# New order of every engine's list in the last two stages of a sparse-attention kernel

**Trace summary.** How to read it: one execution, slowest core, us unless ns; L and a number is a source line. 1 busy time by engine, 2 the same in 40 slices (tenths; PEclk the granted TensorE clock), 3 DMA queues, 4 the chain that set the end, 5 groups by cost and what they waited for, 6 DMA issues and landing times. The chain is left out here.

```text
span 1211.4 us, 32222 instructions
## 1 busy us (share of the span) xinstructions
PE 913.1 (75%) x13863; PEld 558.7 (46%) x13892; DVE 637.5 (53%) x1271; ACT 550.0 (45%) x1570; POOL 270.2 (22%) x192
## 2 busy tenths in 40 slices
PE   3788877766698887657678898765668889777674
PEld 2253453654335354445433536354543534635453
DVE  2635975534163896433436399552424459754342
ACT  1265563334446565333335546533343655643334
POOL 0332620111041470010113165011103326301110
PEclk9999997988799998978779999888888999978787
DMA  7010103210010012311001000131000101022100
GB/s 277 1 32 9 23 20 69 50 38 5 6 29 3 10 23 37 78 32 29 5 5 32 1 18 15 36 86 32 22 6 3 32 9 23 20 51 57 39 5 6
DMA packets 80157, 38.65 MB, mean 32 GB/s; under 512 B 70864, under 2 KB 74960, under 8 KB 79696
## 3 DMA queue, kind: packets, MB, share of 16 engines
q1 hardware_dynamic: 80016, 36.60, 12.4%
HBM read 25.97 MB, written 1.18 MB: 22 GB/s over the span
## 5 line engine op out<-in xcount | busy, mean ns | idle before, releaser
L1496 PE MATMUL PS<-onehot,CX 128*32 128x256 bf16 x3840 | 142.4, 307 | 30.7 <-DVE onehot L1823 18.0
L1696 POOL TENSOR_TENSOR SC<-SC,jrec 128x1024 f32<-128x1024 f32 x24 | 46.4, 1953 | 463.3 <-DVE jrec L1845 463.3
L1496 PEld LDWEIGHTS PS<-onehot,CX 128*32 128x32 bf16 x3840 | 110.7, 108 | 56.0 <-issue 41.9
L1835 DVE TENSOR_TENSOR KA<-PS,consts 128x256 f32<-128x256 f32 x64 | 27.0, 422 | 181.5 <-PE PS L1496 115.5
L1717 ACT ACTIVATE KC<-PS 128x256 f32<-128x256 f32 x64 | 24.4, 386 | 173.0 <-PE PS L1496 172.8
L1823 DVE TENSOR_SCALAR onehot<-idxb,consts 128x1024 bf16<-128x1024 f16 x160 | 92.1, 627 | 17.8 <-DMA idxb<-idx_scratch 11.9
L761 ACT ACTIVATE S<-PS,nmax 128x128 f32<-128x128 f32 x256 | 89.8, 396 | 6.2 <-DVE nmax L1004 6.2
L1577 PE MATMUL PS<-OT,mo 128*128 128x128 f32 x64 | 17.1, 414 | 90.6 <-ACT OT L1751 90.6
L1725 ACT ACTIVATE SC<-PS,jbias 128x256 f32<-128x256 f32 x128 | 58.6, 485 | 50.5 <-DVE jbias L1841 50.5
L675 POOL TENSOR_TENSOR S<-S,rrec 128x1024 f32<-128x1024 f32 x32 | 61.0, 1905 | 79.4 <-DVE rrec L1009 79.4
L413 PE MATMUL PS<-hT,wts 128*128 128x512 f32 x128 | 72.3, 648 | 5.1 <-ACT hT L739 4.0
(11 more groups left out here) (228 smaller groups left out, 1936.5 us busy)
## 6 DMA issues: line engine op xcount, KB each, us to landing
idxb<-idx_scratch SPq DMA_DIRECT2D x64, 256.0 KB, 3.8
v<-v SPq DMA_DIRECT2D x56, 128.0 KB, 2.3
wts<-weights_dram SPq DMA_DIRECT2D x1, 2560.0 KB, 19.4
consts<-consts_dram SPq DMA_DIRECT2D x1, 2291.5 KB, 8.4
qs<-qa SPq DMA_DIRECT2D x32, 64.0 KB, 2.3
x_next<-x_dram SPq DMA_DIRECT2D x4, 256.0 KB, 5.0
out<-o_sb SPq DMA_DIRECT2D x16, 64.0 KB, 1.5
wts<-weights_dram SPq DMA_DIRECT2D x1, 682.0 KB, 10.4
```

Source lines behind the costliest of these rows:

```text
L1496: last = mm(bank[quarter(q), kind * 256:(kind + 1) * 256].rearrange("p (n t) -> p n t", t=16), k.CX[:, j, part, kind * 32:(kind + 1) * 32] ...
L1696: nc.gpsimd.tensor_tensor(part, part, scale.unsqueeze(2).broadcast_to([P, 4, COLS]), ALU.mult).then_inc(a.jnormed.sem, 1)
```

**Timings so far.**

- median of 3 runs: 1217.86 us (1214.5 to 1217.96)
- profiled execution: 1213.2 us, span 1211.4 us
- granted TensorE clock, mean: 0.905
- TensorE matmul busy: 913.1 us (75%)
- VectorE busy: 637.5 us (53%)
- ScalarE busy: 550.0 us (45%)
- GpSimd busy: 270.2 us (22%)
- second batch: bridge starts, attend starts: 461.5 us, 489.2 us
- last batch: last maxima, end of span: 1185.0 us, 1211.4 us
- 8 filler matmuls ahead of the last transposes, last batch: 2.3 us

**Computes.**

```python
xn = layernorm(x)
idx = top_k(where(causal, -inf, where(local, inf, I)), 96)
key_c, value, key_r = (c_kv @ W_uk)[idx], (c_kv @ W_uv)[idx], pope((xn @ W_kr)[idx])
scores = (q_c . key_c + q_r . key_r) * scale
s = softmax(scores) @ value @ W_out
g = silu(ffn(xn))          # two layers: window attention, then gelu-gated MLP
out = x + s * g
```

**Modification.** No operation is added or taken out; the lists at the end of each engine's program in `bridge` and `attend` are put in a new order. The first two tiles and the ends of the lists, and the bridge:

```diff
@@ bridge, tensor @@
             rope_queries(0)
             centre()
+            variance()
             rope_queries(1)
-            variance()
@@ bridge, scalar @@
+            shift_x1()
             exp_ln_table()
-            shift_x1()
             magnitude(0)
+            square_centred()
             exponential(0)
-            square_centred()
...
+            gelu(0)
             keep_content(0)
-            gelu(0)
@@ bridge, vector @@
             softplus(0)
-            turn_rope(0)
-            sum_rope(0)
             norm_hidden()
             local_products(0)
-            local_sums(0)
+            turn_rope(0)
+            hidden(0)
+            sum_rope(0)
             softplus(1)
+            hidden(1)
             turn_rope(1)
             sum_rope(1)
-            hidden(0)
+            local_sums(0)
+            hidden(2)
             local_products(1)
+            add_hidden()
             local_sums(1)
-            hidden(1)
-            hidden(2)
-            add_hidden()
@@ attend, tensor @@
-            local_scores(0)
             gather(0)
             gather(1)
+            local_scores(0)
             gather(2)
             gather(3)
+            far_scores(0)
+            gather(4)
+            gather(5)
             turn_values(0, 0)
-            gather(4)
             turn_values(0, 1)
-            far_scores(0)
-            gather(5)
             gather(6)
             gather(7)
+            local_scores(1)
+            far_scores(1)
             probs_T(0, 0)
             probs_T(0, 1)
-            local_scores(1)
+            gather(8)
             probs_T(0, 2)
             probs_T(0, 3)
+            gather(9)
             turn_values(1, 0)
             turn_values(1, 1)
-            far_scores(1)
-            gather(8)
+            gather(10)
+            gather(11)
             weigh(0)
-            gather(9)
+            gather(12)
             project_out(0)
+            gather(13)
             turn_back(0)
-            gather(10)
+            local_scores(2)
...
             weigh(2)
+            spin(nc, k, k.PS[:, 4, :], 8)
+            spin(nc, k, k.PS[:, 4, :], 9)
             project_out(2)
             turn_back(2)
-            spin(nc, k, k.PS[:, 4, :], 8)
             probs_T(3, 0)
...
+            spin(nc, k, k.PS[:, 4, :], 3)
             weigh(3)
-            spin(nc, k, k.PS[:, 4, :], 9)
             project_out(3)
             turn_back(3)
-            spin(nc, k, k.PS[:, 4, :], 3)
@@ attend, scalar @@
-            keep_values(0, 0)
             keep_content(4)
-            keep_values(0, 1)
             keep_content(5)
             join_exps(0)
             keep_content(6)
             keep_content(7)
+            keep_values(0, 0)
+            keep_values(0, 1)
+            if b < B - 1:
+                next_deviations()
             copy_PT(0, 0)
...
+            keep_content(8)
+            keep_content(9)
+            join_exps(1)
             keep_values(1, 0)
+            keep_content(10)
+            keep_content(11)
             keep_values(1, 1)
-            keep_content(8)
-            join_exps(1)
             copy_OT(0)
@@ attend, vector @@
             keep_rope(0)
+            keep_rope(1)
             one_hots(2)
-            keep_rope(1)
             one_hots(3)
...
             one_hots(5)
-            keep_rope(4)
+            if b < B - 1:
+                next_moments()
             join_max(0)
             one_hots(6)
+            keep_rope(4)
             keep_rope(5)
...
             join_recips(3)
             join_norm(3, 0)
             join_norm(3, 1)
+            gate_out(2)
+            add_residual(2)
             gate_out(3)
```

More of the change, by code:

```diff
@@ L1583, in turn_back @@
                 nc.tensor.transpose(k.Wb[:, 0:P], fT, C("ident")).then_inc(rW.full, 1)
-            local_scores(0)
             gather(0)
             gather(1)
+            local_scores(0)
             gather(2)
             gather(3)
+            far_scores(0)
+            gather(4)
+            gather(5)
             turn_values(0, 0)
-            gather(4)
             turn_values(0, 1)
-            far_scores(0)
-            gather(5)
             gather(6)
             gather(7)
+            local_scores(1)
+            far_scores(1)
             probs_T(0, 0)
             probs_T(0, 1)
-            local_scores(1)
+            gather(8)
             probs_T(0, 2)
             probs_T(0, 3)
+            gather(9)
             turn_values(1, 0)
             turn_values(1, 1)
-            far_scores(1)
-            gather(8)
+            gather(10)
+            gather(11)
             weigh(0)
-            gather(9)
+            gather(12)
             project_out(0)
+            gather(13)
             turn_back(0)
-            gather(10)
+            local_scores(2)
             probs_T(1, 0)
             probs_T(1, 1)
-            gather(11)
             probs_T(1, 2)
             probs_T(1, 3)
-            local_scores(2)
             turn_values(2, 0)
@@ L1619, in _ @@
             far_scores(2)
-            gather(12)
             weigh(1)
-            gather(13)
+            gather(14)
             project_out(1)
+            gather(15)
             turn_back(1)
-            gather(14)
+            local_scores(3)
             probs_T(2, 0)
+            far_scores(3)
             probs_T(2, 1)
-            gather(15)
             probs_T(2, 2)
             probs_T(2, 3)
-            local_scores(3)
             turn_values(3, 0)
             turn_values(3, 1)
-            far_scores(3)
             weigh(2)
+            spin(nc, k, k.PS[:, 4, :], 8)
+            spin(nc, k, k.PS[:, 4, :], 9)
             project_out(2)
             turn_back(2)
-            spin(nc, k, k.PS[:, 4, :], 8)
             probs_T(3, 0)
@@ L1774, in _ @@
             copy_PT(0, 3)
+            keep_content(8)
+            keep_content(9)
+            join_exps(1)
             keep_values(1, 0)
+            keep_content(10)
+            keep_content(11)
             keep_values(1, 1)
-            keep_content(8)
-            join_exps(1)
             copy_OT(0)
-            keep_content(9)
-            keep_content(10)
+            keep_content(12)
+            keep_content(13)
             copy_PT(1, 0)
             copy_PT(1, 1)
-            keep_content(11)
             copy_PT(1, 2)
@@ L1788, in _ @@
             keep_values(2, 1)
-            keep_content(12)
+            copy_OT(1)
             join_exps(2)
[L1791 to L1794, removed]
             keep_content(14)
+            keep_content(15)
             copy_PT(2, 0)
             copy_PT(2, 1)
-            keep_content(15)
             copy_PT(2, 2)
@@ L1801, in _ @@
             keep_values(3, 0)
-            keep_values(3, 1)
             join_exps(3)
             copy_OT(2)
+            keep_values(3, 1)
             copy_PT(3, 0)
@@ L1882, in _ @@
             keep_rope(0)
+            keep_rope(1)
             one_hots(2)
-            keep_rope(1)
             one_hots(3)
             keep_rope(2)
+            keep_rope(3)
             one_hots(4)
-            keep_rope(3)
             one_hots(5)
-            keep_rope(4)
+            if b < B - 1:
+                next_moments()
             join_max(0)
             one_hots(6)
+            keep_rope(4)
             keep_rope(5)
@@ L1896, in _ @@
             keep_rope(6)
+            keep_rope(7)
             one_hots(8)
-            keep_rope(7)
             one_hots(9)
-            keep_rope(8)
             join_max(1)
             one_hots(10)
+            keep_rope(8)
             keep_rope(9)
             one_hots(11)
+            if b < B - 1:
+                norm_next()
+            one_hots(12)
             join_recips(1)
-            gate_out(0)
             keep_rope(10)
-            add_residual(0)
-            one_hots(12)
             keep_rope(11)
             one_hots(13)
+            gate_out(0)
             keep_rope(12)
+            one_hots(14)
+            add_residual(0)
+            one_hots(15)
+            keep_rope(13)
             join_max(2)
[L1914 to L1917, removed]
+            gate_out(1)
             join_recips(2)
-            gate_out(1)
-            one_hots(15)
             add_residual(1)
@@ L1923, in _ @@
             keep_rope(15)
-            if b < B - 1:
-                norm_next()
             join_max(3)
-            gate_out(2)
-            add_residual(2)
             join_recips(3)
```

**After the run.** Faster: a run takes 10.2% less time than it did.

The changed kernel takes 1092.82 us (median, 1087.53 to 1094.82) against 1216.92 us for the kernel before, run beside it: a ratio of 0.898 (95% interval 0.894 to 0.901), 124.1 us in all or 31.0 us per batch. The forecast was 1150 us with a range from 1120; the direction was right and the size was little more than half.

A forecast was written before the change was run, and what follows sets the result against it. TensorE's waits at fixed lists were taken to bound the last stage; 14 us of idle time, 1.5 of drain and 1.5 of bridge make 17 us per batch, 68 in all: 1217.9 to about 1150 us, range 1120 to 1190.

The forecast's parts named there:

- the bridge: First VectorE instruction to first of `attend` on ScalarE: hidden part 0 about 3 us earlier, 1.5 us gained.
- TensorE's waits at fixed lists: Last stage: TensorE, the engine with most work, idles 35.3 of 108 us because of waits in fixed instruction lists.
- two fifths of the idle time: Last stage: earlier scores and gathers filling waits bring back this share of TensorE's 35.3 idle us, 14 us per batch.
- TensorE's own work stays as it is: Last stage: no arithmetic is removed, so TensorE's work of about 73 us in those 108 stays.
- the end of each batch: Drain behind the last maxima: stays a serial chain, but eight filler matmuls (2.3 us) leave it, 1.5 us gained.
- The feared crosswise stall: Late outputs: ScalarE and VectorE stall on banks held longer; drain grows 4 us per batch, 1234 us; slower overall: 0.07.

**Why the prediction was right in direction and too small.**

**The main cause.** The change made the kernel 124.1 us faster, 113 of it in the attention stage between its start and the last tile's maxima (all four batches), where TensorE's idle time fell from 129.3 to 55.9 us. This came in the main from two moves that strengthen each other: the far scores straight behind their own gathers, and the gathers ahead of transposes on TensorE, with the lists of ScalarE and VectorE to fit. Early far scores alone in the old order gave 16 us (1203.46 against 1219.88): tile 1's maxima came 6 us earlier and tile 2's only 0.9, since the next gathers still stood behind waits. The gathers ahead alone, with far scores and outputs put back, gave 45 us with the bridge's 9 (1171.96 against 1217.18). Both together, with only the outputs put back, gave 99 us (1118.3), 9 of it the bridge: 90 where 16 and 36 were to be had one by one. The later outputs add the last 25 (1092.82). With the far scores alone put back the changed kernel took 1155.06 us, half of the gain gone, and 1154.86 us when VectorE's maxima of tiles 0 and 1 were also moved back behind two rope parts.

**That TensorE's waits at fixed lists bounded the stage: right.** TensorE had 129.3 us of idle time there; in the second batch VectorE's wait for gathers fell from 31.8 us to 2.5, and the waits ahead of tile 0's and tile 1's projections went.

**That two fifths of the idle time, 14 us per batch, would come back: too small.** It was 18.3 us of 32.3, nearly three fifths; this is 4.3 of the 14.3 us by which the gain per batch up to the last maxima, 28.3 us, exceeded the forecast. The sum took the waits one at a time; the runs show that they hang together in one loop (gather, rope part, far scores, maxima, exponentials, next tile). Early far scores alone gave about 4 us per batch, and taking them out of the finished order cost 15.6.

**That TensorE's own work stays as it is: this step failed.** Its busy time to the last maxima fell by 10.0 us per batch, the larger part of the 14.3 us that the forecast lacked there. 5.8 of that is the gathers, the same matmuls at a mean of 276 instead of 307 ns, since the granted clock of the stretch rose from 0.84 to 0.87 up to 0.93 to 1.00. Most of the rest, 3.4 us, is in the transposes, of which a quarter moved behind the last maxima, where TensorE had been idle and the stretch hardly grew (24.6 and 24.8 us). One gather of 72 matmuls took 4.03 us before, behind 9.5 us in which TensorE ran only a projection and one transpose, and 2.15 when those waits were filled with matmuls that compute nothing, 1.9 times; the granted clock was 0.50 in the one and 1.00 in the other. The Trainium skill (TensorE: Matmul & The Clock Gate, "Part 1: The HAM clock gate") states two levels for this clock, 1.2 and 2.4 GHz; by that rule, the trace agrees.

**The clock is not the cause of the gain in itself.** With the old order and filler matmuls in the two waits of tiles 0 and 1 the clock was at 0.95 to 0.97 and the gather at 2.15 us, but the kernel took 1208.62 us, 0.8% less (0.4 to 1.1%): of the 2.9 us by which tile 0's residual came earlier in the stage, 2.0 were left at the last maxima. In the new order, where TensorE is busy for over four fifths of the stretch, a shorter gather is likely to be worth more; no run shows how much.

**That the end of each batch would gain 1.5 us: missed.** It gained nothing. The eight fillers left the path (2.3 us), but the 16 transposes that followed them went from about 2.2 to 3.77 us, at a granted clock of 0.50 instead of 1.00 around them, and the projection of tile 2 waited 2.65 us for the copy of tile 3's values, which now stands behind the copy of tile 2's output on ScalarE and holds the bank. The forecast left the fillers' effect on the clock out. That the missing fillers lowered it is likely, but no run put them back.

**That the bridge would gain 1.5 us per batch: right in kind.** It went from 27.6 to 25.4 us, 2.2: hidden part 0 came 3.4 us earlier in the stage.

**The feared crosswise stall** by banks held longer did not decide the outcome: ScalarE waited longer for transposes (78.6 instead of 52.4 us in all), and the one stall named above stood behind the last maxima, in a stretch that grew by 0.2 us, not by the feared 4.

**What stays open.** With the far scores put back and the maxima moved back behind the rope parts, TensorE still waited 7.4 us in the second batch for one-hots that stood behind the maxima; a list with these ahead as well was not run, so part of the 15.6 us may belong to that mismatch. The gathers' earlier places and the lists of ScalarE and VectorE that go with them were run as one part only. Of their 36 us, 31 lies between the maxima of tiles 2 and 3; which of the gathers or list entries gives it was not tried.

**What to carry to other kernels.**

When engines work fixed lists around one loop, don't price a reorder as a share of today's waits, one at a time: put the new lists beside the durations of the trace and follow the loop once through (no run here shows how close that comes), since moves that gain 16 and 36 us alone can gain 90 together. To learn what a part of such a change is worth, take it out of the finished order as well as putting it into the old one; here the two answers were 62 and 16 us. Work can be free where TensorE waits for something else anyway: 20 transposes per batch moved behind the last maxima, and that stretch grew by 0.2 us. And before fillers are taken out, look at the granted clock of what stands behind them.

**What the runs showed of the hardware that was not expected.**

Filling waits with matmuls that compute nothing raised the granted clock from about 0.85 to 0.95 and shortened a gather by 1.9 us, and yet brought under 1%. A higher clock for the same order did not do what the new order did.

One-hots that VectorE builds while GpSimd normalises take longer. In the timeline of the kernel before, three begun beside GpSimd (the third ran after it had ended), and three a little later without it:

```profile
513.82 3.93 POOL L1696 TENSOR_TENSOR SC<-SC,jrec 128x1024 f32<-128x1024 f32 x2 [61.42 <-DVE jrec L1845]
...
514.55 3.87 DVE L1823 TENSOR_SCALAR onehot<-idxb,consts 128x1024 bf16<-128x1024 f16 x3
...
519.01 1.26 DVE L1823 TENSOR_SCALAR onehot<-idxb,consts 128x1024 bf16<-128x1024 f16 x3
```

3.87 against 1.26 us for the same work. In the whole trace the 16 one-hots that overlap a GpSimd instruction take 1.95 us each on average, the other 144 between 0.47 and 0.49. The Trainium skill (SBUF — State Buffer, "SBUF: two separate sides") says that VectorE's two-port operations and GpSimd hold one pair of ports in turn, each for a whole instruction; by that rule, the trace agrees, though no run here took GpSimd away.
